# DLRM tower: one-hot look-ups of 384 columns in place of 256, ids spread one look-up at a time, seven one-hot buffers, a ring of 41 gathered rows

### What is the reference?

```python
e = jnp.stack([tbl_0[ids[:, 0]], ..., tbl_25[ids[:, 25]]], axis=1)       # 2048 x 26 x 128
combined = jnp.concatenate([e, r_dense_x[:, None, :]], axis=1)           # 27 rows a sample
interact = jnp.einsum('bfd,bgd->bfg', combined, combined)
z = interact[:, _TRIU_I, _TRIU_J]                                        # 351 products
h = jnp.concatenate([z, r_dense_x], axis=1)
h = jnp.maximum(h @ W_top1 + b_top1, 0.0)
h = jnp.maximum(h @ W_top2 + b_top2, 0.0)
y = h @ W_top3
```

### What does the change do?

A look-up now takes three tiles (384 columns), so that there are 5 blocks of 9 look-ups (45 in place of 63); the last block has only two tiles and stays at 256 columns. Seven look-ups stand ahead of the first products; look-ups 7 and 8 follow in gaps 0 and 1 of tile 0, and after that 9 look-ups fall on every 12 gaps, to the end of tile 12 as before. The ids are spread for one look-up at a time into one PSUM bank, after the comparisons of the look-up before have read it. There are 7 one-hot buffers in place of 10: VectorE makes seven chunks ahead, and the eighth after it has copied the products of the gap in which the look-up stands. The gathered rows lie in one ring of 41 rows in place of three buffers of 17, and GpSimd waits for the transposes of the row that stood in its place. ScalarE now makes chunks 3 and 7 of the first nine look-ups, and the waits for the last table parts and the weights stand later.

```diff
-OH_BUFS = 10
+OH_BUFS = 7
-LOOKUPS = (TILES // 2 - 1) * NO
-HEAD_LOOKUPS = 8
+LTILES = 3
+WIDTH = LTILES * P
+BLOCKS = -(-(TILES - 2) // LTILES)
+LOOKUPS = BLOCKS * NO
+HEAD_LOOKUPS = 7
-ROW_BUFS = 3
+TILE_SEMS = 3
+ROWS = 41
...
+def columns_of(q):
+    first = 1 + q // NO * LTILES
+    return first * P, min(first + LTILES, LAST) * P
+
+def row_users(t, first, n):
+    units = []
+    for f in range(max(first, NO), first + n):
+        old = t * NG + f - NO - ROWS
+        if old >= 0:
+            units.append(("T", old // NG, (NO + old % NG - gathered_from(old // NG)) // T_UNIT))
+    return units
+
 def lookups_until(n):
-    gaps = GAPS * (LAST - 3) + 3
-    return min(LOOKUPS, HEAD_LOOKUPS + -(-n * (LOOKUPS - HEAD_LOOKUPS) // gaps))
+    if n <= GAPS - 1:
+        return min(NO, HEAD_LOOKUPS + n)
+    return min(LOOKUPS, NO + -(-(n - GAPS + 1) * NO // (GAPS * LTILES)))
...
-        rows = sb("rows", [P, ROW_BUFS, NG, DIM])
+        rows = sb("rows", [P, ROWS, DIM])
-        one_hot = sb("one_hot", [CROWS, OH_BUFS, BLOCK], F32R)
+        one_hot = sb("one_hot", [CROWS, OH_BUFS, WIDTH], F32R)
-        spread_ids = ps("spread_ids", [P, 2, BLOCK])
-        table_out = ps("table_out", [P, 2, BLOCK])
+        spread_ids = ps("spread_ids", [P, 512])
+        table_out = ps("table_out", [P, 512])
...
-                    if t >= ROW_BUFS:
-                        old = min(max(0, first + n - 1 - gathered_from(t - ROW_BUFS)) // T_UNIT,
-                                  len(t_units(t - ROW_BUFS)) - 1)
-                        pool.wait_ge(ring_filled, UNIT_NO["T", t - ROW_BUFS, old] + 1)
+                    users = row_users(t, first, n)
+                    if users:
+                        pool.wait_ge(ring_filled, max(UNIT_NO[user] for user in users) + 1)
...
+            def spread(q):
+                if q == LOOKUPS:
+                    return
+                if q:
+                    pe.wait_ge(one_hot_made, dve_made_count(q - 1, CHUNKS - 1))
+                if q == NO:
+                    pe.wait_ge(ids_converted, 2)
+                a, b = columns_of(q)
+                pe.matmul(ids_of(q), pick[:, q % NO, :], ids16[:, a:b], start=True, stop=True).then_inc(ids_spread, 1)
...
             def look_up(q):
                 k = q % NO
                 if q < NO:
                     pe.wait_ge(lo_made, q + 1)
-                if q > HEAD_LOOKUPS and q % 2:
-                    spread((q + 1) // 2)
                 for c in range(CHUNKS):
                     if by_act(q, c):
                         pe.wait_ge(one_hot_made_act, act_made_count(q, c))
                     else:
                         pe.wait_ge(one_hot_made, dve_made_count(q, c))
-                    if 3 < q < HEAD_LOOKUPS and q % 2 and c == CHUNKS - 2:
-                        spread((q + 1) // 2)
+                    if c == (ACT_CHUNKS[-1] - 1 if q < NO else CHUNKS - 1):
+                        spread(q + 1)
+                    if q < NO - 1 and c == ACT_CHUNKS[-1]:
+                        spread_act(q + 1)
                     if c == 0 and q >= 2:
-                        pe.wait_ge(table_read, q - 1 if q < HEAD_LOOKUPS else q)
+                        pe.wait_ge(table_read, q - 1 if q < NO else q)
...
             for t in range(TILES):
                 for g in range(GAPS):
                     read_products(t, g)
+                    for q in gap_lookups(t, g):
+                        compare_rest(q)
                     if g == GAPS - 1 and t < LAST:
                         for u in range(1, len(t_units(t + 1)), 2):
                             read_transposed(t + 1, u)
...
-                    for q in [*gap_lookups(t, g)[1:], *gap_lookups(t, g + 1)[:1]]:
+                    for q in gap_lookups(t, g + 1):
                         compare_table(q)
```

More of the change, by code:

```diff
@@ L87, in gathered_count @@
 def gathered_count(t, u):
-    return 16 * sum(t_units(v)[u][1] for v in range(t % ROW_BUFS, t + 1, ROW_BUFS) if u < len(t_units(v)))
+    return 16 * sum(t_units(v)[u][1] for v in range(t % TILE_SEMS, t + 1, TILE_SEMS) if u < len(t_units(v)))
+def columns_of(q):
[8 more added lines that the diff above has]
+    return units
 def lookups_until(n):
-    gaps = GAPS * (LAST - 3) + 3
-    return min(LOOKUPS, HEAD_LOOKUPS + -(-n * (LOOKUPS - HEAD_LOOKUPS) // gaps))
+    if n <= GAPS - 1:
+        return min(NO, HEAD_LOOKUPS + n)
+    return min(LOOKUPS, NO + -(-(n - GAPS + 1) * NO // (GAPS * LTILES)))
 def gap_lookups(t, g):
@@ L151, in by_act @@
 def by_act(q, c):
-    return q < HEAD_LOOKUPS and c in ACT_CHUNKS
+    return q < NO and c in ACT_CHUNKS
 def act_made_count(q, c):
-    return sum(by_act(a, d) for a in range(min(q, HEAD_LOOKUPS)) for d in range(CHUNKS)) + sum(
+    return sum(by_act(a, d) for a in range(min(q, NO)) for d in range(CHUNKS)) + sum(
         by_act(q, d) for d in range(c + 1))
@@ L190, in dlrm @@
         tab_lo = sb("tab_lo", [P, NO, CHUNKS, DIM], F32R)
-        looked_up = sb("looked_up", [P, 2, NO, BLOCK])
-        rows = sb("rows", [P, ROW_BUFS, NG, DIM])
+        looked_up = sb("looked_up", [P, 2, NO, WIDTH])
+        rows = sb("rows", [P, ROWS, DIM])
         ct = sb("ct", [P, 2, GROUPS, SBLK, NF])
@@ L209, in dlrm @@
         minus_row = sb("minus_row", [P, CHUNKS])
-        distance = sb("distance", [CROWS, BLOCK])
         pick = sb("pick", [NO, NO, P], F16)
@@ L215, in dlrm @@
         idx = sb("idx", [P, TILES, TABLES], I32)
-        raw = z[:].rearrange("p h c g -> p (h c g)")[:, 0:RAW_BUFS * CHUNKS * DIM].rearrange(
-            "p (r n) -> p r n", r=RAW_BUFS)
+        distance = h1[0:CROWS].rearrange("p c n -> p (c n)")[:, 0:WIDTH]
+        raw = [z[:, int(r < 3)].rearrange("p c g -> p (c g)")[:, r % 3 * CHUNKS * DIM:(r % 3 + 1) * CHUNKS * DIM]
+               for r in range(RAW_BUFS)]
         ids_int = ct[0:NO, 1].rearrange("p g s f -> p (g s f)")[:, 0:BATCH].bitcast(I32)
         ring = [ps(f"ring{r}", [P, 2, 512]) for r in range(2)]
-        spread_ids = ps("spread_ids", [P, 2, BLOCK])
-        table_out = ps("table_out", [P, 2, BLOCK])
+        spread_ids = ps("spread_ids", [P, 512])
+        table_out = ps("table_out", [P, 512])
         mlp = [ps(f"mlp{r}", [P, 2, BLOCK]) for r in range(2)]
@@ L230, in dlrm @@
         dense_loaded = [sem(f"dense_loaded{r}") for r in range(DENSE_BUFS)]
-        gathered = [[sem(f"gathered{r}_{u}") for u in range(NT)] for r in range(ROW_BUFS)]
+        gathered = [[sem(f"gathered{r}_{u}") for u in range(NT)] for r in range(TILE_SEMS)]
         ids_loaded = sem("ids_loaded")
@@ L266, in load_table @@
             for a, b in ((0, WIDE), (WIDE, CROWS)):
-                eng.dma_start(raw[a:b, r, :], src[a:b, :]).then_inc(raw_loaded[r], 16)
+                eng.dma_start(raw[r][a:b, :], src[a:b, :]).then_inc(raw_loaded[r], 16)
         def ct_features(t, first, n):
@@ L283, in gathered_rows @@
                 return looked_up[:, 1].rearrange("p k n -> p (k n)")[:, f * DIM:(f + 1) * DIM]
-            return rows[:, t % ROW_BUFS, f - NO, :]
+            return rows[:, (t * NG + f - NO) % ROWS, :]
         def gram_view(t, gu, b):
@@ L298, in z_free, with ids_of, ids_for_act, hot @@
                 eng.wait_ge(z_stored[t % 2], 16 * SBLK * (t // 2))
-        def ids_bank(q):
-            return ring[1][:, 0, :].rearrange("p (r n) -> p r n", r=2) if q in (2, 3) else spread_ids[:]
+        def ids_of(q):
+            a, b = columns_of(q)
+            return spread_ids[:, 0:b - a]
+        def ids_for_act(q):
+            a, b = columns_of(q)
+            return mlp[1][:].rearrange("p r n -> p (r n)")[:, 0:b - a]
+        def hot(q, c):
+            a, b = columns_of(q)
+            return one_hot[:, (q * CHUNKS + c) % OH_BUFS, 0:b - a]
         def table_bank(q):
-            return (mlp[0] if q < HEAD_LOOKUPS and q % 2 else table_out)[:, 0, :]
+            a, b = columns_of(q)
+            bank = mlp[0][:].rearrange("p r n -> p (r n)") if q < NO and q % 2 else table_out
+            return bank[:, 0:b - a]
         def acc(b, j):
@@ L414, in _, with spread_act @@
                             bass.IndirectOffsetOnAxis(ap=idx[:, t, table:table + 1], axis=0)).then_inc(
-                                gathered[t % ROW_BUFS][u], 16)
+                                gathered[t % TILE_SEMS][u], 16)
         @block.tensor
         def _(pe):
[L419 to L438, removed]
+            def spread(q):
[5 more added lines that the diff above has]
+                    pe.wait_ge(ids_converted, 2)
+                a, b = columns_of(q)
+                pe.matmul(ids_of(q), pick[:, q % NO, :], ids16[:, a:b], start=True, stop=True).then_inc(ids_spread, 1)
+            def spread_act(q):
+                if q:
+                    pe.wait_ge(one_hot_made_act, act_made_count(q - 1, CHUNKS - 1))
+                a, b = columns_of(q)
+                pe.matmul(ids_for_act(q), pick[:, q % NO, :], ids16[:, a:b], start=True, stop=True).then_inc(
+                    ids_spread_act, 1)
```

(94 more changed lines are left out.)

### Where does the old version spend its time?

One profiled execution on the slowest core, in us unless ns is written; L12 is line 12 of the kernel. 1 busy time (PEld: TensorE's weight loads), 2 busy tenths in 40 slices (PEclk: granted clock), 3 DMA queues, 4 the chain that ended last, 5 costly groups with the idle time before them and its releaser, 6 DMA issues.

```text
span 407.4 us, 7529 instructions
## 1 busy us (share of the span) xinstructions
PE 377.5 (93%) x2861; PEld 340.5 (84%) x2861; DVE 290.2 (71%) x581; ACT 207.6 (51%) x409; POOL 284.7 (70%) x299
## 2 busy tenths in 40 slices
PE   2768879898999999999999999999999999999997
PEld 1656769898889888988899988988889889878886
DVE  2984879999886788768986887777887685344210
ACT  3895617273626354463635446363544637555543
POOL 8877877777777777777777777777777777775000
PEclk9996989999999999999999999999999999999999
DMA  7993121434232434225242342324342252444120
GB/s 198 272 255 101 44 54 52 90 69 112 68 74 64 89 89 90 57 69 120 53 87 66 78 106 61 79 67 88 87 88 60 66 123 52 88 88 100 37 43 11
DMA packets 62729, 35.59 MB, mean 87 GB/s; under 512 B 51616, under 2 KB 56441, under 8 KB 62685
## 3 DMA queue, kind: packets, MB, share of 16 engines
q0 software_dynamic: 9280, 19.02, 18.0%
q1 hardware_dynamic: 52694, 15.44, 17.9%
q10 hardware_dynamic: 720, 0.66, 0.6%
HBM read 29.33 MB, written 5.76 MB: 86 GB/s over the span
## 4 chain that ended last, share of the span: by engine, by line
PE 79%; DVE 6%; POOL 5%; ACT 4%; issue 4%; DMA 2%; POOLq 0%; DVEq 0%
PE ring L494 23%; PE table_out L457 13%; PE table_out L458 12%; PE mlp L510 10%; PE mlp L518 7%; PE ring L479 5%; DVE one_hot L712 5%; PE mlp L512 3%; POOL looked_up L412 3%; ACT z L599 2%; PE spread_ids L423 2%; PE mlp L522 2%; POOL rows L412 2%; DMA rows<-in_tbl,idx 2%; ACT ct L594 1%
## 5 line engine op out<-in xcount | busy, mean ns | idle before, releaser
L412 POOL DMA_INDIRECT rows<-in_tbl,idx x272 | 260.7, 958 | 82.9 <-issue 81.7
L712 DVE TENSOR_SCALAR one_hot<-spread_ids,row_no 125x256 fp32r<-125x256 f32 x476 | 190.6, 473 | 2.7 <-PE spread_ids L423 1.5
L457 PE MATMUL table_out<-one_hot,tab_hi 125*128 125x256 f32 x472 | 124.7, 299 | 10.0 <-ACT one_hot L589 4.8
L458 PE MATMUL table_out<-one_hot,tab_lo 125*128 125x256 f32 x472 | 118.3, 286 | 0.0
L730 DVE COPY z<-ring 108x432 f32<-108x432 f32 x64 | 59.7, 933 | 78.0 <-PE ring L494 77.2
L494 PEld LDWEIGHTS ring<-ct 128*108 128x108 f32 x1024 | 105.2, 175 | 9.0 <-issue 4.6
L494 PE MATMUL ring<-ct 128*108 128x108 f32 x1024 | 108.4, 259 | 1.9 <-DVE ct L734 1.0
L457 PEld LDWEIGHTS table_out<-one_hot,tab_hi 125*128 125x128 f32 x472 | 90.8, 192 | 18.7 <-issue 6.1
L458 PEld LDWEIGHTS table_out<-one_hot,tab_lo 125*128 125x128 f32 x472 | 90.9, 193 | 0.0
L599 ACT COPY z<-ring 108x432 f32<-108x432 f32 x64 | 60.2, 941 | 51.8 <-PE ring L494 49.3
L576 ACT COPY looked_up<-table_out 128x256 f32<-128x256 f32 x59 | 22.6, 383 | 71.6 <-PE table_out L458 71.4
(11 more groups left out here) (40 smaller groups left out, 173.0 us busy)
## 6 DMA issues: line engine op xcount, KB each, us to landing
z_dram<-z SPq DMA_DIRECT2D x64, 87.8 KB
rows<-in_tbl,idx POOLq DMA_INDIRECT x272, 2.5
z<-in_tbl SPq DMA_DIRECT2D x9, 448.0 KB
pairs<-z_dram SPq DMA_DIRECT2D x14, 117.0 KB
pairs<-z_dram SPq DMA_DIRECT2D x7, 104.0 KB
w_sb<-in_W_top SPq DMA_DIRECT2D x1, 702.0 KB
dense_t<-in_dense_cols ACTq DMA_DIRECT2D x5, 128.0 KB, 2.5
w_sb<-in_W_top SPq DMA_DIRECT2D x1, 512.0 KB
```

The costliest lines, as they stand in the source:

```text
L412: pool.indirect_dma_start(gathered_rows(t, f), None, tables[table], bass.IndirectOffsetOnAxis(ap=idx[:, t, table:table + 1], axis=0)).then ...
L457: pe.matmul(table_bank(q), tab_hi[0:CROWS, k, c, :], hot, start=(c == 0), stop=False)
L458: pe.matmul(table_bank(q), tab_lo[0:CROWS, k, c, :], hot, start=False, stop=(c == CHUNKS - 1)).then_inc(one_hot_used, 1)
L712: dve.tensor_scalar(one_hot[:, (q * CHUNKS + c) % OH_BUFS, :], ids_bank(q)[0:CROWS, q % 2, :], row_no[0:CROWS, c:c + 1], None, ALU.is_equa ...
```

### How fast was the old version?

| | before |
|---|---|
| time, median of 3 runs | 408.02 us (406.5 to 408.29) |
| the profiled execution's own time | 409.18 us |
| its span in the trace | 407.4 us |
| TensorE matmul busy | 377.5 us, 93% of the span |
| VectorE busy | 290.2 us, 71% |
| ScalarE busy | 207.6 us, 51% |
| GpSimd busy | 284.7 us, 70% (290 gathers) |
| granted TensorE clock, mean | 0.987 |
| chain of waits by engine | PE 79%, DVE 6%, POOL 5%, ACT 4%, issue 4%, DMA 2% |
| a gather's issue to its landing, median | 2.5 us |
| first products of tile 0 | at 48.5 us |

### Did it help?

The kernel now needs 1.9% more time.

| | before | changed |
|---|---|---|
| time, median of 4 runs | 408.15 us (406.5 to 410.2) | 416.37 us (415.42 to 418.34) |
| ratio to before, 95% interval | | 1.0191 (1.0134 to 1.0248) |
| profiled execution: own time, span | 409.18 us, 407.4 us | 415.58 us, 413.7 us |
| TensorE instructions on the page | 2861 | 2556 |
| first products of tile 0 | 48.5 us | 48.6 us |

The change made the kernel slower by 1.9%. The head and the tail are as long as they were; of the 6.3 us that the profiled execution lost, 6.0 lie between the first products and those of tile 15. A single execution differs from the median of its kernel by a microsecond or two, so the 8.2 us between the medians and the 6.3 us between the two traces are the same thing within that.

The account below looks back on a forecast made before the run. TensorE and GpSimd's gathers were both taken as nearly the bound, with only TensorE relieved, by about 9 us (4.8 plus some 4). The last gather lets 4.0 us be kept: 408.0 - 4.0 = 404.0, stated as 404.2 us, range 401.5 to 409.

Parts of the forecast that it names:

- stays off the path: VectorE behind the head: 136 fewer comparisons, each up to half longer than 0.40 us, so it would not delay the kernel.
- TensorE 9 us quicker: TensorE behind the head: fewer columns and fewer look-up starts bring it to the end about 9 us earlier.
- 640 columns fewer: TensorE look-ups behind the head: 640 columns fewer at 7.5 ns for the sixteen matmuls, saving 4.8 us.
- The term for the starts: TensorE look-ups behind the head: 17 starts fewer at 0.2 to 0.3 us each, saving some 4 us.
- GpSimd would set the end: End of tile 15: TensorE waits for the last gather, landing at 375.1 us, so 4.0 of the 9 us are kept.
- should not meet the ring of 41 rows: GpSimd's gathers: it keeps its pace and, by the distance it has, is not held by the ring.
- Head and tail: Before the first products and behind those of tile 15: head unchanged, tail moves along unchanged.
- The way to the other side: Eighth chunk and spreadings: TensorE stands 0.5 us in 38 look-ups, 19 us lost against 9 won, 418 us; slower 0.15.

Follow-up runs that it names:

- the repaired kernel: Changed kernel with four of gap 3's seven comparison chunks ahead of VectorE's copy of gap 3's products, three behind it: 408.87 us, ratio to before 1.0003.

### Why was the prediction wrong?

The forecast was 404.2 us, within 401.5 to 409.0; the changed kernel took 416.4 us against 408.2 before (ratio 1.0191, 1.0134 to 1.0248).

**Main cause.** Between the first products and those of the last tile TensorE waits before its transposes 14.7 us in the changed kernel and 2.6 us in the one before; this stretch is 339.3 us long in place of 333.3, as other waits shrank by 3.1 us and look-ups and products by 2.7. From tile 1 on the look-ups stand in gaps 0, 1 and 3 of a tile. In gap 2, which has none, TensorE runs ahead; VectorE, which takes its work in order, has put seven comparisons of 384 columns (3.73 us) between its copies of gap 2's and gap 3's products, and the transposes of gap 3 need the PSUM buffer that the late copy frees. With four comparisons in place of seven ahead of that copy, and nothing else altered, the waits for it fell from 8.9 to 1.1 us and the kernel took 408.9 us, ratio to before 1.0003 (0.9965 to 1.0041): the whole loss against the kernel before came back (some 2 us of it only because most executions of the kernel before had a lower mean clock; those with 0.992 or more took 406.3 to 407.7 us, where the ten with the copy moved had 0.996). The step that failed is the one on VectorE: I had written that it "stays off the path", because it would make 136 comparisons fewer, and the sum held no term for waits on it. Its busy share did fall, from 71% to 65%, and that said nothing: what counted was how long a piece of its queue a ready copy stands behind. The Trainium skill ("Perfetto Trace Analysis", section "Optimizing Scalar/DVE Operations") says that where ScalarE or VectorE isn't saturated but causes bubbles on other engines, breaking up instructions may let work finish sooner. Here no instruction was broken up: a row of seven was parted as four and three, with the copy between them, and that alone took the kernel from 416.4 to 408.9 us.

**The part on ScalarE.** Another 5.8 us of waits, put down to "issue", stand before the first transposes of a gap 3. In the timeline ScalarE copies the products of gap 2 late there, behind nine small copies of looked-up rows (in tile 0 these begin at 61.8 us, the copy of gap 2's products goes from 63.95 to 64.91, and the transposes start at 65.00, after an idle time of 1.38 us). With the product copy of gap 3 put ahead of three comparisons these 5.8 us stayed as they were. No run took only them away. With the look-ups in gaps 0, 1 and 2 both kinds of wait nearly vanished from 100 us on (10.5 us to 2.3 us), so that this too hangs on the empty gap is likely, but ScalarE's part alone was not isolated.

**TensorE 9 us quicker: wrong in size.** I had 4.8 us for 640 columns fewer and 4 us for 17 fewer starts of a look-up. The matmuls went as assumed, 0.177 us for 384 columns and 0.120 for 256, so nothing is won by width. But look-ups and spreadings together took 121.4 us before and 120.0 after: 1.4 us in place of 9. The term for the starts had the wrong sign. A look-up used to run through in 2.02 us (245.31 to 247.33 us), and two ids were spread together for 0.32 us, so 2.18 us for each: 0.26 us more than its sixteen steps of 0.120, as the price of 0.2 to 0.3 us had it. In the changed kernel the queue stops before the eighth chunk for a spreading of its own. The wide look-up takes 3.36 us, 0.53 more than its steps, and one of the nine that stayed at 256 columns 2.40 us (331.65 to 334.05 us), 0.48 more. So 38 look-ups at about 0.5 us pay some 20 us where 55 at 0.26 paid 14, and this eats up most of what the columns gave. With look-ups of 256 columns and the single spreading kept, a look-up alone in its gap took 2.4 us in place of 2.2 as well. This missing gain and the 5.8 us of waits that stayed fit with the repaired kernel being level with the one before and not below it; neither was taken away by itself.

**GpSimd would set the end: not reached.** I held that TensorE would catch up with the last gather, so that only 4 us of its gain could be kept, and that GpSimd should not meet the ring of 41 rows. The last gather landed at 379.1 us and TensorE came to it at 384.6. GpSimd's pace was as read, 1.25 us a gather, and its last gather came 4 us later, since it waited 7.8 us for free rows in the ring as TensorE fell behind. With three comparisons moved behind the copy it waited 1.2 us and started its last gather at 370.8 us, so these waits are a consequence; the ring of 41 alone, in the kernel before, gave a ratio of 1.0005 (0.9968 to 1.0043).

**Head and tail: right.** I had taken both as unchanged. The first products start at 48.6 against 48.5 us, and from the products of tile 15 to the end there are 25.9 against 25.7 us.

**The way to the other side: right direction, another place.** I had named a rival of 418 us, with TensorE standing 0.5 us in each of 38 look-ups for the eighth chunk or the spreading. The time came near it by luck: the matmuls of the look-ups were never held up by VectorE, and the spreadings only for 2.4 us in all; the waits stood in gap 3, before the transposes, in nearly every tile. It had a chance of 0.15 only, because I had looked at VectorE by its load and not at what stands ahead of each copy.

### What carries over to other kernels?

When work is handed out in bigger and fewer pieces, write down, for each stretch, how long a piece the second engine has in its queue ahead of the next thing that the bounding engine waits for, and where the bounding engine now has less to do; the busy share doesn't show it. If an urgent copy stands behind comparisons for later, split them around it: three comparisons moved behind one copy were worth 1.9% here. And count interruptions of a matmul sequence as well as matmuls: a small matmul put between the seventh and the eighth chunk of a look-up cost 0.45 us here with the stop and the new start.

### What did the runs show of the hardware?

- The cost of these one-hot matmuls went almost wholly with the columns: 0.120 us for 256 and 0.177 us for 384, back to back at the full granted clock, so that a wider one saved next to nothing.
- In the run with gap 3 left empty, TensorE stood still for 2.18 us at about 67 us, and the 16 matmuls of products behind it took 3.19 us in place of 1.68; the granted clock from 70 to 80 us was 0.87. The wait cost up to 1.5 us more than itself there. The length of a wait alone did not tell whether this happened: a wait of 1.99 us just ahead of the first products was followed by a granted clock of 0.59 from 48 to 52 us in this run, of 0.65 in the run with the product copy first, and of 1.00 in the changed kernel, whose clock was 1.00 in every stretch from 40 us on, through waits of 1.4 us at about 64 and 86 us too.
- In the kernel before, a wait of 3.0 us up to 55.2 us was followed by a clock of 0.58 from 56 to 60 us, and from 30 to 40 us it was 0.66. The executions of this kernel differ with their mean clock: 406.3 to 407.7 us at 0.992 or more, 408.4 to 411.9 us at 0.987 or less.
